# Slots of one run of 32 pixels, and a ScalarE copy that walks channels outside

## The chip, the cores and the metric

The kernel runs on one core of one Trainium2 chip. The metric is device time in microseconds (us) of one execution; the median of a few executions is given. The inputs and the output lie in the chip's memory (HBM); the work tensors lie in SBUF (128 partitions) and in the eight PSUM banks.

## What is computed

Two layers act on an image tensor x of 8 images of 256 x 256 pixels with 64 channels, all in float32. Each layer normalizes x by groups of two channels, takes a few low frequencies of a 2-D Fourier transform, multiplies them by complex 64 x 64 matrices, transforms back and adds the result to x.

```
x = x + _L0_conv_ref(_gn(x), L0_conv_w_real, L0_conv_w_imag)        # 12 x 12 modes of fft2
x = x + _L1_conv_ref(_gn(x), L1_conv_kernel_re, L1_conv_kernel_im)  # 32 x 17 modes of rfftn
```

Since every step but the normalization is linear, the modes of both layers can be found from one forward transform of x and from its sums, and one inverse transform gives all that is added to x.

## The kernel before

The kernel has three stages.

**Forward.** Each image is 16.8 MB (8 DMAs of 1024 KB for each of two halves). It is loaded into `ring`, which fills 128 KB of every partition and holds exactly one image in SLOTS = 8 slots. A slot is 2 MB: for each of two height halves (`ht`, 128 image rows, one in each partition) it holds 32 pixels of 64 channels. In the kernel before, these 32 pixels are two runs of 16: one from the left half of the image row and one from the right half (`wf`). `load_x` (L294) issues two DMAs for a slot, one per `ht`, on the queue of SyncE (SP). All loads and all stores of the kernel are issued there, in program order.

TensorE multiplies the image rows by a basis of 34 columns (`row_product`, L369, 16 tiles per image of 8 pixels from each of the slot's two runs, each tile in one of the four PSUM banks 0 to 3). ScalarE copies each product to `rows_f` (`store_rows`, L640). There it lies channel by channel, with WH + EXTRA*WT = 152 pixels per channel, so neighbouring pixels of a channel are 4 bytes apart and neighbouring channels 608 bytes apart. In PSUM a product lies pixel by pixel, so neighbouring channels are 4 bytes apart and neighbouring pixels 256 bytes. TensorE then transposes `rows_f` four channels at a time (`turn_group`, L385, 16 groups), ScalarE stores these (`store_turned`, L647), and the product over the width follows (`column_piece`, `turn_back`, `complex_modes`). The transposes of image b-1 are interleaved with the row products of image b, by an order written out by hand (TURN_TILES, PIECES_AT, BACK_TURN_AT, MODES_AT). In this order ScalarE puts off the copies of tiles 3 and 4 until tile 5, where it does them one after another.

VectorE computes per-channel statistics of each image straight from `ring` (`statistics`, L807, 32 instructions for each half of the ring, slots 0 to 3 and 4 to 7). SP issues the loads of the next image for slots 0 to 3 once the statistics of the first half are done (L308) and the row products have used the slots (L306), and the same for slots 4 to 7.

**Mixing.** The weights of layer 0 (`w_re`, `w_im`, rows of 36,864 bytes, 64 partitions each) are loaded when the last transposes are done, and the modes are multiplied by them (L492). Then 34 chunks of the kernels of layer 1, in rows of 512 bytes, are loaded, turned and multiplied (L538).

**Inverse.** Image by image, TensorE transforms back over the width (L583), ScalarE stores that to `z` (L765), TensorE transforms back over the height (`rows_tile`, L597, 64 tiles per image), and VectorE adds each tile to x in the ring (`add_field`, L993). `write_out` (L336) stores the sum; once a slot's store is complete, SP loads the next image's pixels into it (L294). The ring still holds the last image when this stage begins, so 8 images are stored and 7 loaded. For the slot order of the pixels to agree, the constants `cols_in` (width basis, forward) and `cols` (width basis, back) are built on the host.

Of the kernel before, what the change touches and what calls it, by code (L numbers as in the profile page):

```python
# [26 lines left out]
B, H, W, C = 8, 256, 256, 64  # L27
P = 128
HT = H // P
WF, WH = 2, W // 2  # L30
M0 = 12
MR, NR = 17, 17
# [7 lines left out]
SLOTS = 8  # L40
WS = WH // SLOTS
SLOT = HT * WF * WS * C
WT = 8
# [40 lines left out]
HALVES = HALF + HB  # L84
# [24 lines left out]
def constants():  # L109

    early, late = np.zeros((P, EARLY_W)), np.zeros((P, LATE_W))

    def put(t, where, name, value, row=0):
        a, w = where[name]
        value = value.reshape(value.shape[0], -1)
        t[row:row + value.shape[0], a:a + value.shape[1]] = value

    m, n, h = np.arange(MR), np.arange(NR), np.arange(H)
    angle = 2 * np.pi * ((h[:, None] * m[None, :]) % H) / H
    basis = np.stack([np.cos(angle), np.sin(angle)], -1)  # L120
    put(early, EARLY, "rows", basis.reshape(HT, P, MR, 2).transpose(1, 0, 2, 3))
    column_basis = basis.reshape(WF, P, NR, 2).transpose(1, 0, 3, 2)
    put(early, EARLY, "cols_in", np.stack([column_basis, np.roll(column_basis, -EXTRA * WT, axis=0)], 1))
    eye, none = np.eye(C), np.zeros((C, C))
    blocks = {"turn": [[none, -eye], [eye, none]], "flip": [[eye, none], [none, -eye]],
              "flipturn": [[none, eye], [eye, none]], "minus_j": [[none, eye], [-eye, none]]}
    for name, b in blocks.items():
        put(early, EARLY, name, np.block(b).T)
    put(early, EARLY, "place_re", np.hstack([0.5 * eye, none]))
    put(early, EARLY, "place_im", np.hstack([none, 0.5 * eye]))  # L130
    put(early, EARLY, "place_conj", np.hstack([none, -0.5 * eye]))
    pair = np.kron(np.eye(G), np.ones((2, 2))) / (2 * NPIX)
    put(early, EARLY, "pair", np.block([[pair, pair], [pair, pair]]))
    put(early, EARLY, "pair_top", np.block([[pair, pair], [none, none]]))
    put(early, EARLY, "spread", np.tile(np.kron(np.eye(G), np.ones((1, 2))), (1, 2)) / (2 * NPIX))
    put(early, EARLY, "ones", np.ones((P, 1)))
    put(early, EARLY, "eps", np.full((P, 1), EPS))
    top = np.repeat([1.0, 0.0], C)[:, None]
    put(early, EARLY, "minus_n_top", -NPIX * top)
    put(early, EARLY, "two_top", 2 * top)  # L140
    put(late, LATE, "ident", np.eye(P))
    back = np.zeros((P, BACK_W))
    weight = np.where(n == 0, 1.0, 2.0)[:, None]
    for name, value in (("rows", basis.transpose(1, 2, 0).reshape(HB, H)),
                        ("cols", (basis.transpose(2, 1, 0) * weight).reshape(2 * NR, W))):
        for row in (0, HALF):
            put(back, BACK, name, value, row)
    return early.astype(np.float32), late.astype(np.float32), back.astype(np.float32)


def spectral_layers(nc, x, w_re, w_im, k_re, k_im, early_c, late_c, back_c, out):
    ctx = ExitStack()
    with ctx:
# [23 lines left out]
        banks = ctx.enter_context(nc.psum_tensor("banks", [P, 8, BANK], F32))  # L177
# [10 lines left out]
        xs = ring[:, :].rearrange("p (s ht wf w c) -> p s ht wf w c", s=SLOTS, ht=HT, wf=WF, w=WS)  # L188
# [3 lines left out]
        def part(a, w, rows=P):  # L192
            return arena[0:rows, a:a + w], a + w


        rows_f, at = part(0, C * (WH + EXTRA * WT), HALVES)
        rows_t, at = part(at, 2 * HB * C)
        cols_t, at = part(at, ML * 2 * C, HALVES)
        cols_f, at = part(at, 2 * MR * NR)
        bn, at = part(at, 2 * G * 6)  # L200
        sqa, at = part(at, 2 * G * 2)
        sqb, at = part(at, 2 * G * 2)
        sumsq, at = part(at, B * G)
        assert at <= arena.shape[1]
        rows_f = rows_f.rearrange("k (c w) -> k c w", c=C)
# [49 lines left out]
        x_loaded = [sem(f"x_loaded{s}") for s in range(SLOTS)]  # L255
        banks_cleared = sem("banks_cleared")
        rows_done, rows_stored = sem("rows_done"), sem("rows_stored")
# [17 lines left out]
        field_done, added = sem("field_done"), sem("added")  # L275
        stored = [sem(f"stored{s}") for s in range(SLOTS)]

        x_dram = x.rearrange("b (ht p) (wf s w) c -> b s ht p wf (w c)", p=P, wf=WF, s=SLOTS)
        out_dram = out.rearrange("b (ht p) (wf s w) c -> b s ht p wf (w c)", p=P, wf=WF, s=SLOTS)
        k_dram = [k.rearrange("x y i j -> (x y i j)").rearrange("(k g p ej) -> k p g ej", g=KG, p=P, ej=2 * C)  # L280
                  for k in (k_re, k_im)]

# [3 lines left out]
        @block.sync  # L286
        def _(sp):
            a = EARLY["rows"][1]
            sp.dma_start(early[:, 0:a], early_c[:, 0:a]).then_inc(row_basis_loaded, 16)

            def load_x(b, s):
                for ht in range(HT):
                    src = x_dram[bass.ds(b, 1), s, ht].rearrange("b p wf n -> p (b wf) n")
                    sp.dma_start(xs[:, s, ht].rearrange("p wf w c -> p wf (w c)"), src).then_inc(x_loaded[s], 16)  # L294

            load_x(0, 0)
            load_x(0, 1)
            sp.dma_start(early[:, a:], early_c[:, a:]).then_inc(consts_loaded, 16)
            sp.dma_start(late[:, :], late_c).then_inc(consts_loaded, 16)
            for s in range(2, SLOTS):  # L300
                load_x(0, s)
            sp.dma_start(back[:, :], back_c).then_inc(back_loaded, 16)
            with sp.Fori(1, B) as b:
                for s in range(SLOTS):

                    sp.wait_ge(rows_done, (b - 1) * TILES + 2 * s + 2)  # L306
                    if s % 4 == 0:
                        sp.wait_ge(stats_done, (b - 1) * TILES + 2 * s + 2)  # L308
                    load_x(b, s)


            sp.wait_ge(turned, B * GROUPS)
            for rows, w in ((slice(0, C), w_re), (slice(C, P), w_im)):
                sp.dma_start(w0v[rows], w.rearrange("c o m n -> c o (m n)")).then_inc(w0_loaded, 16)

            def load_k(k, i):
                for ri in range(2):
                    src = k_dram[ri][k] if isinstance(k, int) else \
                        k_dram[ri][bass.ds(k, 1)].rearrange("k p g ej -> p (k g) ej")
                    sp.dma_start(rawv[:, i, :, ri].rearrange("p g e j -> p g (e j)"), src).then_inc(k_loaded[i], 16)  # L320


            sp.wait_ge(y0_done, 5)
            load_k(0, 0)
            load_k(1, 1)
            with sp.Fori(1, CHUNKS // 2) as kk:
                for i in range(2):
                    sp.wait_ge(regrouped_act, (kk - 1) * 2 + i + 1)
                    sp.wait_ge(regrouped_dve, (kk - 1) * 2 + i + 1)
                    load_k(2 * kk + i, i)  # L330

            def write_out(b, s, k):
                for ht in range(HT):
                    sp.wait_ge(added, k * FT + (s * HT + ht + 1) * (FT // SLOTS // HT))
                    dst = out_dram[bass.ds(b, 1), s, ht].rearrange("b p wf n -> p (b wf) n")
                    sp.dma_start(dst, xs[:, s, ht].rearrange("p wf w c -> p wf (w c)")).then_inc(stored[s], 16)  # L336

            def image(k, b, again):
                for s in range(SLOTS):
                    write_out(b, s, k)  # L340
                    if again and s >= 2:
                        sp.wait_ge(stored[s - 2], k * 32 + 32)
                        load_x(k, s - 2)
                if again:
                    for s in (SLOTS - 2, SLOTS - 1):
                        sp.wait_ge(stored[s], k * 32 + 32)
                        load_x(k, s)

            image(0, B - 1, True)
            with sp.Fori(1, B - 1) as k:  # L350
                image(k, k - 1, True)
            image(B - 1, B - 2, False)
            for s in range(SLOTS):
                sp.wait_ge(stored[s], B * 32)
# [279 lines left out]
        def _(act):  # L634
            def store_rows(b, odd, t, reused):
                act.wait_ge(rows_done, b * TILES + t + 1)
                if reused and t == EXTRA:
                    act.wait_ge(turned, b * GROUPS)
                at = t + TILES if odd and t < EXTRA else t
                nc.scalar.copy(rows_f[:, :, at * WT:(at + 1) * WT].rearrange("k c w -> k w c"),  # L640
                               banks[0:HALVES, t % 4, :].rearrange("k (w c) -> k w c", c=C)).then_inc(rows_stored, 1)

            def store_turned(b, g, reused):
                act.wait_ge(turned, b * GROUPS + g + 1)
# [386 lines left out]
```

## Time and profile before

| | us |
|---|---|
| median of 3 runs (1230.52 to 1233.24) | 1230.94 |
| the profiled execution, its own time | 1221.34 |
| its span in the trace | 1219.5 |
| forward stage, in the trace | 0 to about 376 |
| mixing stage | about 376 to 590 |
| inverse stage | about 590 to 1219.5 |

The trace gives for each engine when it is busy and what it waits for. The share of the DMA engines is the mean over the core's 16, and can go a little above 1.0 where packets overlap. SPq is the sequencer of SyncE, which issues the DMAs.

### The profile page before, as it was taken

What the parts mean: (1) busy time and instruction counts of PE and PEld (TensorE: products, weight loads), DVE (VectorE), ACT (ScalarE), POOL (GpSimd) and SP (SyncE); (2) the same over time, 40 slices, a digit from 0 to 9 for tenths busy, and PEclk for the clock granted to TensorE, in tenths of its full rate; (3) what the DMA queues carried; (4) which work ended last, traced back from release to release, by engine and by line L of the source; (5) the groups of instructions that cost most, each with busy time, mean ns of one, the idle gap of its engine ahead of it and who ended that gap; (6) DMA issues with size and microseconds to landing.
All of it is one profiled execution on the core that took longest, in us unless ns stands there. A gap on an engine that the chain in (4) does not pass through costs nothing.

```text
span 1219.5 us, 23710 instructions
## 1 busy us (share of the span) xinstructions
PE 1002.4 (82%) x9050; PEld 583.3 (48%) x9050; DVE 737.4 (60%) x1289; ACT 491.3 (40%) x592; POOL 9.5 (1%) x6
## 2 busy tenths in 40 slices
PE   5699999999996869997898987788788767877760
PEld 1144343443444869997555544444444334444430
DVE  1988988988986044443567764465465444654560
ACT  3477777776775014443333422323223123122100
POOL 0000000000000020000000000000000000000000
PEclk9999999999999879997799987878778788888785
DMA  9999999999986035550499999999999999999998
GB/s 355 369 409 362 358 388 382 361 368 403 363 325 136 20 87 157 169 157 17 161 372 394 414 417 419 419 421 419 407 415 396 407 405 400 406 415 408 409 417 342
DMA packets 136773, 410.07 MB, mean 336 GB/s; under 512 B 7200, under 2 KB 42144, under 8 KB 136608
## 3 DMA queue, kind: packets, MB, share of 16 engines
q1 hardware_dynamic: 136736, 409.54, 86.8%
q8 instruction: 28, 0.46, 0.2%
q14 instruction: 9, 0.07, 0.0%
HBM read 275.29 MB, written 134.22 MB: 336 GB/s over the span
## 4 chain that ended last, share of the span: by engine, by line
DMA 35%; PE 27%; SPq 18%; DVE 13%; issue 2%; ACT 2%; DVEq 0%; ACTq 0%
DMA ring<-in_x 21%; DMA out<-ring 12%; SPq L294 11%; DVE arena L807 9%; SPq L336 7%; PE banks L538 6%; PE banks L597 5%; PE banks L369 4%; PE banks L583 3%; PE banks L521 3%; PE banks L492 3%; DMA arena<-in_L_conv_w_imag 2%; DVE ring L993 2%; PE banks L385 1%; PE banks L527 1%
## 5 line engine op out<-in xcount | busy, mean ns | idle before, releaser
L993 DVE TENSOR_TENSOR ring<-ring,banks 128x512 f32<-128x512 f32 x512 | 322.3, 683 | 271.3 <-DMA ring<-in_x 165.8
L597 PE MATMUL banks<-z,back 64*128 64x512 f32 x1024 | 355.6, 754 | 113.7 <-DVE ring L993 94.8
L807 DVE BATCH_NORM_STATS2 arena<-ring 128x6 f32<-128x512 f32 x512 | 305.3, 678 | 62.2 <-DMA ring<-in_x 62.2
L765 ACT COPY z<-banks 128x512 f32<-128x512 f32 x128 | 131.8, 1029 | 390.7 <-PE banks L583 390.7
L369 PE MATMUL banks<-ring,early 128*34 128x512 f32 x1024 | 250.2, 613 | 36.2 <-DMA ring<-in_x 34.2
L597 PEld LDWEIGHTS banks<-z,back 64*128 64x128 f32 x1024 | 140.5, 220 | 195.2 <-DVE ring L993 142.3
L640 ACT COPY arena<-banks 98x512 f32<-98x512 f32 x128 | 179.4, 1465 | 80.9 <-PE banks L369 80.4
L583 PEld LDWEIGHTS banks<-back,qs 64*34 64x34 f32 x4096 | 132.9, 118 | 111.5 <-issue 109.7
L583 PE MATMUL banks<-back,qs 64*34 64x64 f32 x4096 | 153.1, 231 | 1.6 <-ACT qs L757 1.6
L369 PEld LDWEIGHTS banks<-ring,early 128*34 128x34 f32 x1024 | 66.2, 113 | 162.8 <-issue 99.6
L647 ACT COPY arena<-banks 128x272 f32<-128x272 f32 x128 | 70.1, 683 | 25.9 <-PE banks L385 25.9
L538 PE MATMUL banks<-arena 128*64 128x64 f32 (+3 forms) x1088 | 69.5, 222 | 0.0
L538 PEld LDWEIGHTS banks<-arena 128*64 128x64 f32 x1088 | 66.3, 138 | 4.1 <-issue 0.2
L385 PEld LDWEIGHTS banks<-late,arena 98*128 98x128 f32 x512 | 46.1, 144 | 41.4 <-issue 20.0
L385 PE MATMUL banks<-late,arena 98*128 98x98 f32 x512 | 55.5, 257 | 1.6 <-ACT arena L640 1.5
L757 ACT COPY qs<-banks 34x512 f32<-34x512 f32 (+1 forms) x40 | 38.4, 989 | 38.5 <-PE banks L567 38.3
L924 DVE TENSOR_TENSOR arena<-xm,small 128x128 f32<-128x128 f32 x34 | 9.9, 292 | 52.5 <-PE banks L538 52.5
L521 PE MATMUL banks<-late,arena 128*128 128x128 f32 x272 | 38.9, 288 | 1.0 <-ACT arena L722 1.0
L728 ACT COPY arena<-banks 128x512 f32<-128x512 f32 x34 | 21.3, 627 | 45.5 <-PE banks L521 44.3
L492 PE MATMUL banks<-arena 128*64 128x64 f32 (+3 forms) x288 | 32.1, 280 | 8.2 <-DMA arena<-in_L_conv_w_imag 8.2
L398 PE MATMUL banks<-arena,early 128*34 128x512 f32 (+1 forms) x160 | 37.2, 528 | 1.3 <-ACT arena L647 1.3
L492 PEld LDWEIGHTS banks<-arena 128*64 128x64 f32 x288 | 32.0, 204 | 8.9 <-DMA arena<-in_L_conv_w_imag 8.9
(92 smaller groups left out, 367.7 us busy)
## 6 DMA issues: line engine op xcount, KB each, us to landing
ring<-in_x SPq DMA_DIRECT2D x240, 1024.0 KB, 14.6
out<-ring SPq DMA_DIRECT2D x128, 1024.0 KB, 16.7
arena<-in_L_conv_kernel_re SPq DMA_DIRECT2D x34, 256.0 KB, 2.9
arena<-in_L_conv_kernel_im SPq DMA_DIRECT2D x34, 256.0 KB, 3.2
arena<-in_L_conv_w_real SPq DMA_DIRECT2D x1, 2304.0 KB, 14.7
arena<-in_L_conv_w_imag SPq DMA_DIRECT2D x1, 2304.0 KB, 25.6
early<-in_early_c SPq DMA_DIRECT2D x1, 710.0 KB, 12.5
back<-in_back_c SPq DMA_DIRECT2D x1, 256.0 KB, 16.4
```

Of the source, the lines that this page charges most:

```text
L294: sp.dma_start(xs[:, s, ht].rearrange("p wf w c -> p wf (w c)"), src).then_inc(x_loaded[s], 16)
L336: sp.dma_start(dst, xs[:, s, ht].rearrange("p wf w c -> p wf (w c)")).then_inc(stored[s], 16)
L369: last = nc.tensor.matmul(banks[half * HALF:half * HALF + HB, t % 4], row_basis[:, ht], xs[:, t // 2, ht, half, (t % 2) * WT:(t % 2 + 1) * ...
L385: last = nc.tensor.transpose(banks[:, 4 + g % TURN_BANKS, j * P:j * P + HALVES], rows_f[:, g * CG + j, odd * EXTRA * WT:odd * EXTRA * WT + ...
L492: last = nc.tensor.matmul(banks[0:C, 3 + t, (a - f0) * 2 * B:(f + 1 - f0) * 2 * B], w0v[:, :, f], xs0f[:, a:f + 1], start=True, stop=True)
L538: last = nc.tensor.matmul(banks[0:C, 6 + i, a * 2 * B:(f + 1) * 2 * B], ktv[:, i, f], xstv[:, i, a:f + 1], start=True, stop=True)
L583: last = nc.tensor.matmul(banks[half * HALF:half * HALF + HB, ZBANKS[n % 4], c * PW:(c + 1) * PW], qsv[0:KROWS, zg * ZG + c, :], inverse_b ...
L597: nc.tensor.matmul(banks[:, 4 + t % 4, :], inverse_basis("rows", half, ht * P, P), zv[half * HALF:half * HALF + KROWS, j % 2, w_at:w_at + ...
L640: nc.scalar.copy(rows_f[:, :, at * WT:(at + 1) * WT].rearrange("k c w -> k w c"), banks[0:HALVES, t % 4, :].rearrange("k (w c) -> k w c", ...
L765: nc.scalar.copy(zg_view[:, j % 2, zg * ZG:(zg + 1) * ZG, :], banks[:, ZBANKS[n % 4], :].rearrange("p (o w) -> p o w", o=ZG)).then_inc(z_s ...
L807: last = nc.vector.bn_stats(bnv[:, hf, g, :], xpos[:, hf, g])
L993: v.tensor_tensor(dst, dst, banks[:, 4 + t % 4, :].rearrange("p (w c) -> p w c", c=C), ALU.add).then_inc(added, 1)
```

## The change

A slot now holds one run of 32 adjacent pixels (the ring, its views and all sizes in SBUF stay). The first 16 pixels of the run take the place of the left half's 16, the other 16 that of the right half's. In HBM the source and the destination of a slot's DMA are therefore rows of 8192 contiguous bytes in place of pairs of rows of 4096 bytes; a DMA still moves 1024 KB over 128 partitions, and there are as many of them, in the same order. The width bases are permuted to match, on the host (`width_basis`); their shape stays. In `store_rows` both sides of the copy are walked with the channel outside and the 8 pixels inside: the writes are runs of 8 floats (32 bytes), the reads from PSUM step by 256 bytes. Number, order and waits of the instructions stay on every engine.

```
@@ constants
+    width_basis = basis.reshape(SLOTS, WF, WS, NR, 2).transpose(1, 0, 2, 3, 4).reshape(W, NR, 2)
-    column_basis = basis.reshape(WF, P, NR, 2).transpose(1, 0, 3, 2)
+    column_basis = width_basis.reshape(WF, P, NR, 2).transpose(1, 0, 3, 2)
...
-                        ("cols", (basis.transpose(2, 1, 0) * weight).reshape(2 * NR, W))):
+                        ("cols", (width_basis.transpose(2, 1, 0) * weight).reshape(2 * NR, W))):
@@ spectral_layers
-        x_dram = x.rearrange("b (ht p) (wf s w) c -> b s ht p wf (w c)", p=P, wf=WF, s=SLOTS)
-        out_dram = out.rearrange("b (ht p) (wf s w) c -> b s ht p wf (w c)", p=P, wf=WF, s=SLOTS)
+        x_dram = x.rearrange("b (ht p) (s n) c -> b s ht p (n c)", p=P, s=SLOTS)
+        out_dram = out.rearrange("b (ht p) (s n) c -> b s ht p (n c)", p=P, s=SLOTS)
@@ load_x
-                    src = x_dram[bass.ds(b, 1), s, ht].rearrange("b p wf n -> p (b wf) n")
-                    sp.dma_start(xs[:, s, ht].rearrange("p wf w c -> p wf (w c)"), src).then_inc(x_loaded[s], 16)
+                    src = x_dram[bass.ds(b, 1), s, ht].rearrange("b p n -> p (b n)")
+                    sp.dma_start(xs[:, s, ht].rearrange("p wf w c -> p (wf w c)"), src).then_inc(x_loaded[s], 16)
@@ write_out
-                    dst = out_dram[bass.ds(b, 1), s, ht].rearrange("b p wf n -> p (b wf) n")
-                    sp.dma_start(dst, xs[:, s, ht].rearrange("p wf w c -> p wf (w c)")).then_inc(stored[s], 16)
+                    dst = out_dram[bass.ds(b, 1), s, ht].rearrange("b p n -> p (b n)")
+                    sp.dma_start(dst, xs[:, s, ht].rearrange("p wf w c -> p (wf w c)")).then_inc(stored[s], 16)
@@ store_rows
-                nc.scalar.copy(rows_f[:, :, at * WT:(at + 1) * WT].rearrange("k c w -> k w c"),
-                               banks[0:HALVES, t % 4, :].rearrange("k (w c) -> k w c", c=C)).then_inc(rows_stored, 1)
+                nc.scalar.copy(rows_f[:, :, at * WT:(at + 1) * WT].rearrange("k c w -> k c w"),
+                               banks[0:HALVES, t % 4, :].rearrange("k (w c) -> k c w", c=C)).then_inc(rows_stored, 1)
```

## Rows read from the trace of the kernel before

**Rows 1.** The page: busy shares, then 40 slices of 30.5 us

```profile
PE 1002.4 (82%) x9050; PEld 583.3 (48%) x9050; DVE 737.4 (60%) x1289; ACT 491.3 (40%) x592; POOL 9.5 (1%) x6
DMA  9999999999986035550499999999999999999998
GB/s 355 369 409 362 358 388 382 361 368 403 363 325 136 20 87 157 169 157 17 161 372 394 414 417 419 419 421 419 407 415 396 407 405 400 406 415 408 409 417 342
```

**Rows 2.** The chain that ended last, 98 to 163 us (start, length, what)

```profile
98.69 19.18 DMA ring<-in_x
...
117.99 15.32 DVE arena L807 x26
...
133.42 3.66 DVE arena L807 x6
...
137.28 0.54 SPq L294
...
143.49 19.45 DMA ring<-in_x
```

**Rows 3.** Stretches: length, busy us (instructions) by engine, then PEclk, DMA share, GB/s

```profile
98.00:143.00 45.00, 44.17 (x250) 18.74 (x251) 39.21 (x68) 34.60 (x42) 0.00 (x0) 1.00 0.97 376
64.00:90.00 26.00, 25.63 (x148) 12.07 (x148) 21.93 (x40) 19.74 (x25) 0.00 (x0) 1.00 1.02 409
137.00:140.00 3.00, 3.00 (x15) 1.49 (x12) 1.65 (x4) 2.72 (x2) 0.00 (x0) 1.00 0.42 91
```

**Rows 4.** The same columns, in the inverse stage

```profile
620.00:1180.00 560.00, 450.37 (x4771) 256.42 (x4772) 319.57 (x526) 149.55 (x148) 0.00 (x0) 0.84 1.02 410
1190.00:1210.00 20.00, 0.00 (x0) 0.00 (x0) 0.00 (x0) 0.00 (x0) 0.00 (x0) 0.50 1.03 421
940.00:950.00 10.00, 7.79 (x132) 4.77 (x126) 3.40 (x6) 4.04 (x4) 0.00 (x0) 1.00 1.02 372
```

**Rows 5.** The same columns, where other row lengths than 4096 bytes move

```profile
455.00:550.00 95.00, 95.00 (x1245) 90.67 (x1244) 46.41 (x118) 43.16 (x87) 0.00 (x0) 1.00 0.55 161
17.00:20.00 3.00, 2.54 (x12) 0.47 (x8) 0.00 (x0) 2.30 (x3) 0.00 (x0) 1.00 1.01 378
8.00:11.00 3.00, 0.49 (x2) 0.22 (x4) 0.00 (x0) 0.00 (x0) 0.00 (x0) 1.00 1.01 399
```

**Rows 6.** DMA issues by line: count, KB each, median us to landing

```profile
ring<-in_x SPq DMA_DIRECT2D x240, 1024.0 KB, 14.6
out<-ring SPq DMA_DIRECT2D x128, 1024.0 KB, 16.7
```

**Rows 7.** ScalarE's copies by line: ns min/median/max, first and last start us, forms

```profile
L640 ACT COPY arena<-banks x128: 1417/1437/1567, 14.2 to 366.8; 98x512 f32<-98x512 f32 x128
L656 ACT COPY arena<-banks x24: 259/586/716, 83.7 to 381.0; 98x512 f32<-98x512 f32 x16, 34x128 f32<-34x128 f32 x8
L673 ACT COPY xm<-banks x16: 649/682/735, 98.0 to 385.5; 128x272 f32 x12, 128x272 f32<-128x272 f32 x4
L765 ACT COPY z<-banks x128: 1012/1028/1072, 572.8 to 1155.7; 128x512 f32<-128x512 f32 x128
```

**Rows 8.** Timeline of the last image's forward stage (start, length, instructions)

```profile
324.73 1.91 PE L369 MATMUL banks<-ring,early 128*34 128x512 f32 x8 [0.59 <-DMA ring<-in_x]
...
342.72 6.59 ACT L640 COPY arena<-banks 98x512 f32<-98x512 f32 x5
344.25 1.91 PE L369 MATMUL banks<-ring,early 128*34 128x512 f32 x8 [0.27 <-ACT arena L640]
...
361.85 18.57 DVE L807 BATCH_NORM_STATS2 arena<-ring 128x6 f32<-128x512 f32 x31 [1.87 <-DMA ring<-in_x]
...
368.32 7.29 PE L385 MATMUL banks<-late,arena 98*128 98x98 f32 x64 [1.53 <-ACT arena L640]
```

**Rows 9.** Timeline of SP's queue at the end of the inverse stage

```profile
1165.76 38.72 SPq L336 DMA_DIRECT2D out<-ring  x16
```

## The prediction

> **What bounds the kernel now.** I read the page's slices first. The DMA engines are busy in every slice of the forward and of the inverse stage, while TensorE, VectorE and ScalarE have 82, 60 and 40 per cent [rows 1]. That does not yet say that DMA is the bound, so I read each stage by stretches and by the chain of waits.
>
> In the inverse stage DMA is the bound, without a gap. From 620 to 1180 us its share is 1.02 and it moves 410 GB/s, with TensorE busy for 450 of 560 us and VectorE for 320 [rows 4]. At the very end, where no engine computes, it moves 421 GB/s [rows 4]. Between are dips, such as 372 GB/s in 940 to 950 us, at an unchanged share of 1.02 [rows 4]: the packets take longer there, the queue is not empty. SP issues the last sixteen stores in 38.72 us, 2.42 us each [rows 9]. At 421 GB/s 1.05 MB take 2.49 us, so SP is held back by the queue, not the reverse.
>
> The forward stage is a loop. The chain shows it: VectorE's statistics of one half of the ring run from 117.99 to 137.08 us (15.32 and 3.66 us and a small gap), SP issues the next loads for that half from 137.28, and the last of the eight lands at 143.49 + 19.45 = 162.94 [rows 2], where the statistics of that half begin again. The period is 163.06 - 117.99 = 45.1 us: 19.1 us of VectorE, and 25.9 us from the first issue to the last landing. Of these 25.9 us, 8 x 1.05 = 8.39 MB at 409 GB/s [rows 3] explain 20.5; the rest is start and end of the transfers. The other half of the ring runs the same loop, half a period later. In its pause the DMA rate falls to 91 GB/s for 3 us [rows 3]. So DMA is not quite full here (376 GB/s over a period [rows 3]), and of each image only one half's transfer lies on the loop.
>
> TensorE is the third party. In one period it is busy 44.2 us of 45 [rows 3]. In the last image it starts at 324.73, when data is there, and reaches the closing transposes at 368.32 [rows 8]: 43.6 us for an image, against a period of 45.1. It has 1.5 us of slack per image. ScalarE is busy 34.6 us of 45 [rows 3].
>
> **The change, part by part.**
>
> *DMA rows of 8192 bytes.* 240 loads and 128 stores of 1024 KB [rows 6] now consist of half as many packets, each twice as long. No trace row has such a packet, so I bound its time from both sides. One engine's time per packet is 16 x share x length / rate. For 4096 bytes: 16 x 1.02 x 4096 / 410 = 163.0 ns [rows 4]. For 512 bytes (the kernels of layer 1): 16 x 0.55 x 512 / 161 = 28.0 ns [rows 5]. A line through both has 37.7 ps per byte and 8.7 ns per packet. On that line 8192 bytes take 317.3 ns, against 2 x 163.0 = 326.0: 2.7 per cent less. That is the favourable end. The other end is nothing: the share above 1.0 says that packets overlap, so the 8.7 ns may already be hidden behind the next packet. Nothing in these two rows excludes a loss either; that is a rival below. I take the middle, 1.3 per cent, since part of the fixed time is hidden by an overlap that is there but small (2 per cent of the engine's time), and part not.
>
> The Trainium skill has a rule for this (DMA: Bandwidth & Descriptors, section Why small descriptors are slow): about 3 extra cycles per packet on an internal bus that moves 32 bytes a cycle. By it 4096 bytes take 131 cycles and 8192 bytes 259 in place of 262, 1.1 per cent less; the whole change would then give about 10 us. The trace has no row that separates these cycles.
>
> In the inverse stage the saturated stretch is 620 to about 1217 us, 597 us. 1.3 per cent of it is 7.8 us. The first 30 us of the stage, in which the queue is not full, stay.
>
> In the forward stage 1.3 per cent of the 20.5 us on the loop is 0.27 us a period, for 8 images 2.1 us. VectorE's 19.1 us do not change: it reads the same bytes at the same places of the ring. TensorE's slack of 1.5 us is more than 0.27, so it does not become the bound at this size (it would at a gain of 7 per cent).
>
> *The bases.* They are permuted on the host, with the same size. Cost nothing; nothing needs to cover them.
>
> *TensorE's operands.* `row_product` reads the same places of the ring, `rows_tile` writes the same. Nothing.
>
> *ScalarE's copy.* Contiguous copies give a base: 586 ns for 512 elements and 259 ns for 128 [rows 7], 0.85 ns per element. The copy of the row product has 512 elements, written 608 bytes apart, and takes 1437 ns [rows 7], 851 ns over the base, 1.66 ns per element. Writes 32 bytes apart (L673, 272 elements, 682 ns [rows 7], against 381 by the base) cost 1.1 ns per element more; 256 bytes apart (L765, 1028 ns [rows 7]) 0.86. After the change only every eighth write jumps: 64 jumps x 1.66 = 106 ns, so 0.69 us if the reads are free. The reads from PSUM now step by 256 bytes, which no copy here does. Below they cost nothing; above I price each like a 608-byte write, and get 0.69 + 0.85 = 1.54 us. I take 0.7 us: the nearest rows, on the same kind of copy, show the extra time where the writes jump. 16 copies x 0.74 us free ScalarE of 11.8 us per image.
>
> Beside it stands what the Trainium skill says in SBUF — State Buffer, section Door 1: The DMA port swizzle: SBUF has lines of 16 bytes, PSUM of 8, and access that leaves the line each time is slow, in PSUM for matmuls above all. Runs of 32 bytes are two full lines, as the change has it; for the reads the same rule speaks against it. By it the copy would come out nearer to 1.0 than to 0.7 us, and the sum below would stay.
>
> Little of that freed time is on the path. ScalarE is not the bound, and TensorE waits for data once per image anyway. What counts is the last image, behind which the chain runs through TensorE and ScalarE into the mixing stage: there TensorE waits 0.27 us at 344.25 for the first of five copies in a row, and about 0.8 us at the end for the last copy (the closing transposes wait 1.53 us in all for it [rows 8]; the copy gets 0.74 shorter). Together 1.1 us. It can't give much more, since the last data lands just before 361.85 [rows 8] and two row tiles and the modes still follow it. At the upper price of the copy this becomes a loss of about 0.2 us.
>
> **Sum.** 7.8 + 2.1 + 1.1 = 11.0 us. The profiled execution (1221.3 us) would go to 1210.3. Its time lies 9.6 us below the median of the runs shown, so I apply the same difference to the median: 1230.9 - 11.0 = 1219.9, that is 1220 us.
>
> **The rivals.**
>
> *A, the packets' fixed time is hidden anyway.* For it speaks the share above 1.0, and that 4096-byte packets reach 421 GB/s unhindered. Then only the 1.1 us at ScalarE stay: 1230 us, not to be told from no change.
>
> *B, the dips go too.* They take the mean from 421 to 410 GB/s [rows 4], 2.6 per cent. If they come from two streams (x and out) that change places in HBM every 4096 bytes, half as many changes could remove a good part. With all of them and the favourable packet price the inverse stage gains 5.3 per cent of 597, 32 us, and the forward stage 4; with half the dips and 1.3 per cent, 15.6 + 2.1 + 1.1 = 19 us, 1212 us. Against it: the dips come and go while the access pattern stays the same.
>
> *C, longer rows go slower (slower than before).* The only rows in the trace longer than 4096 bytes are not fast: while the constants with rows of 710 KB / 128 = 5.5 KB move (17 to 20 us) the rate is 378 GB/s, against 399 a little earlier [rows 5]. The mechanism would be that an engine stays on one partition and on one place of HBM for longer, and that a transfer ends with its slowest engine. Against it: a few rows of 512 bytes move in the same 3 us, and single microseconds scatter by as much. It decides from a rate 0.5 per cent lower on (3.8 us, less 1.1). At 1 per cent lower it costs 6.0 + 1.6, less 1.1: 6.5 us, 1237 us; at the 5 per cent of these rows it would be 1268 us.
>
> *D, the PSUM reads make the copy dear (slower than before).* In an image eight copies stand in TensorE's way (three in the tiles that carry three groups each, five in a row [rows 8]). TensorE's slack of 1.5 us is used up when a copy takes 0.19 us more than now, 1.62 us. With reads priced twice (586 + 2 x 851 = 2.29 us) it is 8 x 0.85 - 1.5 = 5.3 us per image, 42 us in all, less the 9.9 us of the DMA: 1263 us. Against it: nothing in the rows of this copy costs more than 1.66 ns per element over the base.
>
> *E, a deeper queue.* SP is held back by the queue [rows 9]. If it counts packets, it will hold twice the bytes. Landing times (14.6 and 16.7 us [rows 6]) would grow, the rate would not, since the engines are full either way. No time of its own; within the main case.
>
> **How the numbers follow.** Main case 0.50 (by itself 1212 to 1227 us), A 0.20, B 0.12, C 0.13, D 0.05. A measurement of this kernel can tell about 0.2 per cent, 2.5 us, from no change. The main case and B are faster: 0.62. A is within: 0.20. C and D are slower: 0.18. The range of 8 in 10 takes in the main case, A, most of B and the mild part of C: 1207 to 1235 us. It contains the favourable packet price: 16.1 + 4.4 + 1.1 = 21.6 us, 1209.
>
> **What would show it.** The packets of the x transfers twice as long and half as many. In the inverse stage a rate of about 415 GB/s at a share of 1.02 over 560 us in place of 410, and 425 or so at the end in place of 421. In the forward stage a period of 44.8 us in place of 45.1. ScalarE's row copy at 0.7 us. The time from the last data to the weights' load about 1 us shorter. The prediction is wrong if the rate does not move (A), if a stretch with longer rows has more or deeper dips (C), or if the copy is above 1.6 us and TensorE waits for it in every image (D).

## The result, and the profile after

The changed kernel takes 1200.62 us (median of 4 runs, 1193.98 to 1201.44), against 1230.73 us before: a ratio of 0.975 with a 95 per cent interval of 0.970 to 0.980. I had forecast 1220 (1207 to 1235). The direction was right and the size was not: the gain of 30 us is nearly three times the 11 us forecast. The profiled execution takes 1201.4 us, span 1199.7.

The page of the changed kernel, busy shares and the rate in slices of 30.0 us, against [rows 1]:

```profile
PE 996.8 (83%) x9050; PEld 574.7 (48%) x9050; DVE 737.9 (62%) x1289; ACT 389.9 (32%) x592; POOL 9.5 (1%) x6
GB/s 387 404 392 411 403 378 404 375 406 393 356 207 158 18 97 167 157 157 1 184 394 423 423 426 426 427 428 416 416 428 371 427 408 401 428 405 403 425 407 333
```

ScalarE has lost 101 us of busy time; VectorE is as before, and TensorE within 1.5 per cent. The slices of the forward stage (the first eleven) have mostly gone up, by far more than those of the inverse stage. The DMA issues (columns as in [rows 6]) and the count of packets:

```profile
DMA packets 89669, 410.07 MB, mean 342 GB/s; under 512 B 7200, under 2 KB 42144, under 8 KB 42400
ring<-in_x SPq DMA_DIRECT2D x240, 1024.0 KB, 15.1
out<-ring SPq DMA_DIRECT2D x128, 1024.0 KB, 20.8
```

The page of the kernel before counted 136773 packets, so the transfers of x and out have half as many. Stores now land after 20.8 us in place of 16.7: the queue holds more bytes (below, at rival E).

The timeline of the forward stage, at the points where VectorE's statistics of the first half begin for the first and for the last image, and where SP can request the weights:

```profile
25.52 1.88 DVE L809 BATCH_NORM_STATS2 arena<-ring 128x6 f32<-128x512 f32 x3 [20.36 <-DMA ring<-in_x]
...
324.79 1.88 DVE L809 BATCH_NORM_STATS2 arena<-ring 128x6 f32<-128x512 f32 x3 [0.37 <-issue]
...
358.91 0.56 SPq L316 DMA_DIRECT2D arena<-in_L_conv_w_real  x1
```

And the same three points in the kernel before:

```profile
28.65 3.66 DVE L807 BATCH_NORM_STATS2 arena<-ring 128x6 f32<-128x512 f32 x6 [23.50 <-DMA ring<-in_x]
...
340.90 0.69 DVE L807 BATCH_NORM_STATS2 arena<-ring 128x6 f32<-128x512 f32 x1 [3.52 <-DMA ring<-in_x]
...
375.63 0.54 SPq L314 DMA_DIRECT2D arena<-in_L_conv_w_real  x1
```

So the forward stage is 16.7 us shorter. 3.1 us of it are won before the first statistics, 13.0 us in seven periods of the loop ((340.90 - 28.65) / 7 = 44.6 us before, (324.79 - 25.52) / 7 = 42.75 after), and 0.6 us behind the last. One transfer of the chain after, against [rows 2]:

```profile
107.50 0.33 SPq L296
...
112.27 17.88 DMA ring<-in_x
```

From the first issue (107.50) to the last landing (130.15) it now takes 22.7 us, where it took 25.7 (137.28 to 162.94). This one is of the second half of the ring, the one of [rows 2] of the first. From the end of a half's statistics to their next start both halves took 25.9 to 26.0 us before; now the second takes 23.0 and the first 23.9. An issue takes 0.33 us in place of 0.54. The number of rows is not the reason: in e3 below a DMA has 256 rows of 4096 bytes, as many as before, and an issue takes 0.37 us.

The stretches (columns as in [rows 3]), first four of the changed kernel:

```profile
92.00:106.00 14.00, 14.00 (x84) 5.62 (x84) 14.00 (x24) 8.57 (x16) 0.00 (x0) 1.00 1.02 427
620.00:1180.00 560.00, 434.20 (x4700) 246.99 (x4694) 314.56 (x518) 144.24 (x142) 0.00 (x0) 0.86 1.01 416
720.00:760.00 40.00, 34.19 (x360) 19.52 (x358) 22.06 (x36) 12.15 (x12) 0.00 (x0) 0.85 1.01 426
1170.00:1190.00 20.00, 0.00 (x0) 0.00 (x0) 0.00 (x0) 0.00 (x0) 0.00 (x0) 0.50 1.01 428
```

then two of the kernel before that answer to the first and the third:

```profile
104.00:119.00 15.00, 15.00 (x102) 7.12 (x101) 10.56 (x20) 11.27 (x17) 0.00 (x0) 1.00 1.02 411
720.00:760.00 40.00, 33.44 (x260) 18.74 (x258) 23.77 (x42) 9.97 (x10) 0.00 (x0) 0.71 1.03 419
```

Pure loading in the forward stage runs at 427 GB/s, not 411 (3.9 per cent more). Where loads and stores mix it is 426 against 419 (1.7 per cent), and the stores at the end 428 against 421 [rows 4], 1.7 per cent too. The mean over the inverse stage is 416 against 410 [rows 4]; the dips have not gone.

In the two profiled executions only 3.1 us are won behind the request for the weights (1199.7 - 358.91 = 840.8 us, before 1219.5 - 375.63 = 843.9). Part of this is the draw: this profiled execution of the kernel before is 9.6 us under its median, and two kernels with the same row lengths have 849.4 and 852.1 us there (e1, e6 below). Against those two the changed kernel wins 9 to 11 us behind the request. Another part is the clock. Twelve products of the mixing stage (`64x384`, from 417.37 us) took 7.59 us in place of 4.13, most of them at the lower of TensorE's two levels, 1.2 GHz. The granted clock was 0.79 in 415 to 420 us and 0.50 in 420 to 425; in the stretches before that match, 432 to 437 and 437 to 442, it was 1.00 and 0.89. TensorE had been multiplying without a pause for 32 us in both. The change is not the cause: with rows of 8192 bytes e5 and e7 need 4.13 us for these products, and with rows of 4096 bytes e1 and e6 need 6.87 and 7.87.

### The profile page after: what moved, and what is told of

It is laid out like the page before. It is cut to its first block, busy times and chain, and to the rows that moved or that the text cites. A ratio compares the mean times of both kernels' runs of the same rounds, so it can differ in the third digit from the quotient of the medians.

```text
span 1199.7 us, 23710 instructions
## 1 busy us (share of the span) xinstructions
PE 996.8 (83%) x9050; PEld 574.7 (48%) x9050; DVE 737.9 (62%) x1289; ACT 389.9 (32%) x592; POOL 9.5 (1%) x6
## 4 chain that ended last, share of the span: by engine, by line
DMA 51%; PE 24%; DVE 12%; SPq 7%; issue 2%; ACT 1%; DVEq 0%; ACTq 0%
DMA out<-ring 36%; DMA ring<-in_x 13%; DVE arena L809 9%; PE banks L540 6%; SPq L296 4%; PE banks L371 4%; PE banks L599 4%; PE banks L523 3%; PE banks L494 3%; PE banks L585 2%; DMA arena<-in_L_conv_w_imag 2%; SPq L338 2%; DVE ring L995 1%; PE banks L387 1%; PE banks L529 1%
## 5 line engine op out<-in xcount | busy, mean ns | idle before, releaser
L371 PE MATMUL banks<-ring,early 128*34 128x512 f32 x1024 | 244.1, 608 | 24.9 <-DMA ring<-in_x 24.6
L585 PEld LDWEIGHTS banks<-back,qs 64*34 64x34 f32 x4096 | 129.6, 116 | 108.8 <-issue 106.9
L585 PE MATMUL banks<-back,qs 64*34 64x64 f32 x4096 | 149.5, 228 | 1.6 <-ACT qs L759 1.6
L371 PEld LDWEIGHTS banks<-ring,early 128*34 128x34 f32 x1024 | 62.2, 113 | 152.1 <-issue 117.3
L642 ACT COPY arena<-banks 98x512 f32<-98x512 f32 x128 | 73.1, 590 | 139.0 <-PE banks L371 139.0
L649 ACT COPY arena<-banks 128x272 f32<-128x272 f32 x128 | 67.7, 665 | 31.7 <-PE banks L387 31.7
L387 PEld LDWEIGHTS banks<-late,arena 98*128 98x128 f32 x512 | 45.7, 143 | 39.5 <-issue 19.1
## 6 DMA issues: line engine op xcount, KB each, us to landing
out<-ring SPq DMA_DIRECT2D x128, 1024.0 KB, 20.8
```

Of the source, the lines that this page charges most:

```text
L371: last = nc.tensor.matmul(banks[half * HALF:half * HALF + HB, t % 4], row_basis[:, ht], xs[:, t // 2, ht, half, (t % 2) * WT:(t % 2 + 1) * ...
L387: last = nc.tensor.transpose(banks[:, 4 + g % TURN_BANKS, j * P:j * P + HALVES], rows_f[:, g * CG + j, odd * EXTRA * WT:odd * EXTRA * WT + ...
L585: last = nc.tensor.matmul(banks[half * HALF:half * HALF + HB, ZBANKS[n % 4], c * PW:(c + 1) * PW], qsv[0:KROWS, zg * ZG + c, :], inverse_b ...
L649: nc.scalar.copy(rows_tv[:, :, :, g * CG:(g + 1) * CG].rearrange("w half k c -> w c half k"), banks[:, 4 + g % TURN_BANKS, :].rearrange("w ...
```

## The experiments

Theory after the result: the length of the DMA rows carries the gain, through a time per packet that I had halved, and the period of the forward loop holds both halves' transfers. Rivals: ScalarE's faster copy relieved the forward loop; the neighbouring place in HBM helps, not the length; fewer issues help.

**e1, the copy alone** (the kernel before with the new `store_rows`).

```
-   nc.scalar.copy(rows_f[...].rearrange("k c w -> k w c"), banks[...].rearrange("k (w c) -> k w c", c=C))
+   nc.scalar.copy(rows_f[...].rearrange("k c w -> k c w"), banks[...].rearrange("k (w c) -> k c w", c=C))
```

> The kernel before with the new walk of the row-product copy alone; slots stay two runs of 16 pixels. Theory T (the longer DMA rows carry nearly all of the gain): the copy takes 0.59 us as in the changed kernel, but the forward loop (45.1 us a period) stays at 44.5 to 45.1, and only 1 to 2 us are won at the end of the forward stage; ratio 0.997 to 1.000. Rival R (ScalarE and TensorE held the forward loop): the period falls to about 43 and 10 us or more are won, ratio 0.990 or less.

Measured: 0.999 (0.997 to 1.001). The copy fell from 1437 ns to about 590, and the period stayed, (341.51 - 28.80) / 7 = 44.7 us. Of the 106 us that ScalarE gains it spends 76 more waiting for TensorE (156.4 in place of 80.4 us before these copies). The rival falls.

**e2, the layout alone** (the changed kernel with the old copy).

> The changed kernel with the old walk of the copy (1437 ns): 8192-byte rows alone. Theory T: nearly the whole gain, but TensorE's own time for an image is 43.6 us with the slow copy, against 42.2 with the fast one, so the period cannot fall under 43.6 (changed kernel: 42.6 on average): 7 x 1.0 = 7 us less gain in the forward stage than the changed kernel has, ratio 0.980 to 0.985. Rival T2 (layout alone gives all): same as the changed kernel, 0.975. Rival R: ratio above 0.99.

Measured: 0.974 (0.969 to 0.979), the same as the changed kernel within the intervals. The period is (325.02 - 25.63) / 7 = 42.8 us. I had expected 0.980 to 0.985, and that is missed. The layout gives all that can be told, and my floor of 43.6 us for TensorE was none: with the same products and the same copy an image now takes less. The 43.6 us of [rows 8] held more than TensorE needs; that it was waits for the copies and for data is my reading.

**e3, loads in rows of 4096 bytes again** (new slots, new copy; each DMA takes one half of the runs, of both height halves).

```
-                for ht in range(HT):
-                    src = x_dram[bass.ds(b, 1), s, ht].rearrange("b p n -> p (b n)")
...
+                for h in range(WF):
+                    src = x_dram[bass.ds(b, 1), s, h].rearrange("b p ht n -> p (b ht) n")
...
```

> The changed kernel, its slots and its copy, but each load DMA moves one 16-pixel half of the runs of both height halves: rows of 4096 bytes again, as many DMAs, the stores keep 8192. Theory P (the packet length is what counts): the forward loop goes back to a rate of 409 GB/s and a period of 44 to 45 us, TensorE's faster copy notwithstanding; of the forward gain of about 16.7 us at most 4 stay, the inverse stage loses half of its rate gain; ratio to the kernel before 0.990. Rival L (it is the place in HBM: 8192 bytes next to each other in place of two 4096 bytes 32 KB apart): the time stays near the changed kernel's, 0.975 to 0.98.

Measured: 0.987 (0.984 to 0.990). The period goes back to (337.24 - 26.92) / 7 = 44.3 us, and the weights are requested at 372.8 us.

**e4, the changed kernel again**, on the chip of e1 to e3.

> The changed kernel once more, as the yardstick on the same chip: ratio 0.975 by all theories.

Measured: 0.972 (0.968 to 0.976). Its inverse stage has 416 GB/s, its period is (321.13 - 25.66) / 7 = 42.2 us: two executions of one kernel differ by 0.5 us a period.

**e5, stores in rows of 4096 bytes**, by the same edit in `write_out`, with one wait for the whole slot.

> The changed kernel with its 8192-byte load rows, but the stores in rows of 4096 bytes (one DMA per 16-pixel half of the runs, over both height halves, issued when the whole slot is added). The run with 4096-byte loads gave 0.987 to the kernel before, the changed kernel 0.972. Theory P (each packet of either direction costs a fixed time): the forward stage stays at the changed kernel's 359 us until the weights are requested, the inverse stage loses about 128 of its 240 x-transfers' gain; ratio 0.977 to 0.981. Rival Q (loads carry all of it): 0.972 to 0.974.

Measured: 0.982 (0.978 to 0.986). The weights are requested at 357.1 us, so the forward stage keeps its whole gain. The later start of the stores is not what costs: in e12 below they also wait for the whole slot, with rows of 8192 bytes (in one DMA), and it is no slower than the changed kernel.

**e6, loads and stores in rows of 4096 bytes**, both edits.

> The new slots and the new copy, but loads and stores both in rows of 4096 bytes. What is left against the kernel before is the place in HBM (the two 4096-byte rows of a slot are neighbours and go in two DMAs) and the copy. Theory P: 0.995 to 1.000, since only the packet length mattered. Rival L (neighbouring bytes in HBM help by themselves): 0.985 to 0.990. If P holds, forward loop periods of 44.5 to 45.1 us.

Measured: 0.995 (0.993 to 0.997). With rows of 4096 bytes, the neighbouring place and the new copy together are worth 0.5 per cent, 6 us. They come in the forward stage: the weights are requested at 369.9 us here and at 372.8 in e3, against 375.6 before and 376.6 in e1. Since e1 has the new copy too, these 3 to 7 us belong to the place in HBM or to the way the rows are dealt to the two DMAs of a slot; which of them is open. The rest goes with the row length, and the two directions add: loads 0.995 to 0.982 (1.3 per cent, 16 us; with long stores 0.987 to 0.972, 1.5 per cent), stores 0.995 to 0.987 (0.8 per cent, 10 us; with long loads 0.982 to 0.972, 1.0 per cent).

**e7, one load DMA of 2 MB per slot**, rows of 8192 bytes.

```
-                for ht in range(HT):
-                    src = x_dram[bass.ds(b, 1), s, ht].rearrange("b p n -> p (b n)")
...
+                src = x_dram[bass.ds(b, 1), s].rearrange("b p ht n -> p (b ht) n")
...
```

> The changed kernel with one load DMA of 2 MB per slot (rows of 8192 bytes) in place of two of 1 MB: half as many load issues, the same packets. Theory P (packets): no change against the changed kernel, 0.972 +- 0.002. Rival I (the issue of each DMA and its start and end cost time in the forward loop): the forward loop gets another 0.5 us or more shorter a period, 0.968 or less.

Measured: 0.971 (0.968 to 0.975), not to be told from the changed kernel. The period is (320.12 - 25.77) / 7 = 42.05 us.

**e8, load rows of 16384 bytes** (slots in pairs, 2 MB per DMA; a pair is loaded when both its stores are complete).

```
+        xs = ring[:, :].rearrange("p (s2 ht s1 wf w c) -> p s2 ht s1 wf w c", s2=SLOTS // 2, ht=HT, s1=2, wf=WF, w=WS)
...
+                    if again and s >= 3 and s % 2:
+                        sp.wait_ge(stored[s - 3], k * 32 + 32)
...
```

> A candidate: the ring's slots in pairs, so that a load moves rows of 16384 bytes (2 MB per DMA, half as many load DMAs); stores stay at 8192. Slots of a pair are loaded together, in the inverse stage when both stores are complete. Theory P: a fixed time per packet that gave about 3 per cent of the read rate from 4096 to 8192 gives half of that again, 1.5 per cent of the loads; TensorE's 42.2 us per image then bounds the forward loop, so 1 to 3 us there and 2 to 4 in the inverse stage, less what the coarser pairs cost: 0.968 to 0.973. Rival S (there is a ceiling at about 430 GB/s): 0.972 or a little more.

Measured: 0.985 (0.981 to 0.988), against 0.968 to 0.973 expected, and 1 per cent slower than the changed kernel. The period is (321.33 - 25.45) / 7 = 42.3 us, no worse, but the weights are requested only at 360.8 us, 39.5 behind the start of the last first-half statistics in place of 34.1; TensorE now waits for whole pairs. In the inverse stage SP waits for both stores of a pair before it loads, and the queue runs short of work. Such a stretch (columns as in [rows 3]):

```profile
1096.00:1100.00 4.00, 4.00 (x74) 2.45 (x72) 2.57 (x4) 1.91 (x3) 0.00 (x0) 1.00 0.85 299
```

From 1060 us on, six stretches of 4 us have a DMA share of 0.73 to 0.88; the changed kernel has none under 0.94 between 620 and 1188 us, and 1.01 and 426 GB/s in this one. Behind the request for the weights this kernel takes 849.9 us, the changed one 840.8. So the coarser hand-over, as I read these stretches, costs more than the longer rows give.

**e9, the transfers alone** (no computation, one execution; eight stages of three images, each with its own row form, loads and stores never mixed). Stretches inside the stages, in this order: loads of 4096 bytes far apart, of 4096 side by side, of 8192, of 16384; then stores likewise. The columns are length, POOL busy, PEclk, DMA share and GB/s.

> Transfers alone: no computation at all (every other part of the kernel is left out, out holds copied rows of x). Eight stages of three images (50 MB) each: loads in rows of 4096 bytes 32 KB apart, 4096 bytes side by side, 8192, 16384; then stores in the same four forms. 48 DMAs of 1 MB a stage (24 of 2 MB with 16384). Theory P (a fixed time per packet of about 5 ns): loads 409 to 413, 409 to 413, 423 to 427, 430 to 433 GB/s; stores 419 to 421, 419 to 421, 428, 431. Rival S (a ceiling at 428 GB/s or so): 16384 as 8192. Rival C (the load rate in the kernel is held down by the engines that work beside it): all loads at 420 or more, 4096 included.

```profile
20.00:120.00 100.00, 0.00 (x0) 1.00 1.03 410
140.00:240.00 100.00, 0.00 (x0) 1.00 1.03 410
270.00:360.00 90.00, 0.00 (x0) 1.00 1.01 422
380.00:480.00 100.00, 0.00 (x0) 1.00 1.01 429
510.00:610.00 100.00, 0.00 (x0) 1.00 1.02 406
640.00:740.00 100.00, 0.00 (x0) 1.00 1.02 404
760.00:860.00 100.00, 0.00 (x0) 1.00 1.01 420
890.00:970.00 80.00, 0.00 (x0) 1.00 1.01 429
```

One engine's wall time per packet is 16 x length / rate. Loads: 4096 bytes 159.8 ns, 8192 bytes 310.6, 16384 bytes 611.1. Doubling a row saves 2 x 159.8 - 310.6 = 9.0 ns, and the next doubling 2 x 310.6 - 611.1 = 10.1 ns. A fixed time of 9 to 10 ns per packet fits both. Both are about twice the 5 ns that I expected here. Stores save 10.8 ns (406 to 420 GB/s) and 13.1. But for stores of 4096 bytes I had expected 419 to 421 GB/s, as at the end of the kernel before, where only stores move at 421 [rows 4]; the stage has 406. The same last stretch of the changed kernel has 428 (above), where this stage has 420; a packet takes 155.7 ns there with 4096 bytes and 306.2 with 8192, a saving of about 5 ns. Why stores alone are slower in this run than at the end of the kernels is open, so the saving per doubled store row of 4096 bytes is known only as 5 to 11 ns. To the rates the place in HBM makes no difference (410 and 410, 406 and 404). The 410 GB/s for loads of 4096 bytes stand without any computation, so no other engine held the forward rate down.

**e10, e11, e12: five rounds on one chip**: e7's kernel, the changed kernel, and one with a single 2 MB DMA per slot in both directions.

> The candidate with one 2 MB load DMA per slot once more, in five rounds on the same chip as the changed kernel: 0.968 to 0.972 against the kernel before; if the issues cost anything, below the changed kernel's by 0.001 or more.

> The changed kernel in five rounds on the same chip as the candidates, as their yardstick: 0.972 to 0.975.

> The candidate with loads and stores in one 2 MB DMA per slot. A store then waits for the whole slot. If only packets count, as the candidate with loads alone, 0.968 to 0.972; if the later stores drain the queue, 2 to 5 us slower.

Measured: 0.971 (0.969 to 0.973), 0.973 (0.971 to 0.975), and 0.970 (0.967 to 0.972); medians 1195.3, 1199.7 and 1194.6 us. The candidates' medians lie 4 to 5 us below the changed kernel's, but the intervals overlap, so that they are faster than the changed kernel is likely and not shown. Against the kernel before both are clearly faster.

## Why the prediction was wrong

*The bound.* Right. DMA bounds the inverse stage, and the forward stage is a loop through DMA, SP and VectorE.

*The packet price* failed first. The line through 512 and 4096 bytes gave 8.7 ns per packet and 2.7 per cent. I halved it to 1.3, since a share above 1.0 showed overlap. With no computation the fixed time is 9 to 10 ns for loads, 2.9 per cent from 4096 to 8192 bytes (410 to 422 GB/s), so for loads the favourable end was the truth, and nothing of it was hidden. The overlap was already in the rates of both rows and in the line. The Trainium skill's 3 cycles a packet (DMA: Bandwidth & Descriptors, section Why small descriptors are slow) led to 1.1 per cent, and these runs do not agree: in e9 loads measure 2.9 per cent and stores 3.4, at the end of the kernels stores 1.7. In the inverse stage, where loads and stores mix, 1.7 per cent appear (419 to 426), near my 1.3. There the term was small by a quarter: 1.7 per cent of 597 us is 10 us, against 7.8. That the halving came out nearly right there is luck: its reason was the hidden overlap.

*The forward term* failed most: 2.1 us predicted, and 16.7 us came in the two profiles. Two steps were wrong. The rate of pure loading rose by 2.9 per cent (e9) to 3.9 (in the kernel), not by 1.3. And I let only one half's transfer of 20.5 us shrink and held all else of the period fixed, because the chain shows one half. At 2.9 to 3.9 per cent that gives 0.6 to 0.8 us a period. Measured are 1.9 in the two profiles, and 1.7 between e6 (44.1) and e5 (42.35), whose forward stages differ only in how the loads are cut into rows. So one half's transfer at these rates is not all that shrinks; this much is shown.

My reading of it is that both halves' transfers count, since both go through the same DMA engines, which are busy 97 per cent of the period [rows 3]. The second half's statistics before stand here:

```profile
138.42 19.07 DVE L807 BATCH_NORM_STATS2 arena<-ring 128x6 f32<-128x512 f32 x32 [1.35 <-DMA ring<-in_x]
```

They end at 157.5 us and release this half's loads, while the first half's last load lands only at 162.94: the second half waits for the engines. Both transfers, 41 us of the 44.6, at 2.9 to 3.9 per cent give 1.2 to 1.6 us a period. This fits and is argued, not shown: the first half's loads come after a pause of the engines (53 GB/s in 138 to 139 us) and do not wait for the second's. What is left, 0.1 to 0.7 us a period, lies at the start and end of the transfers, which I had taken as fixed: after the pause, 140 to 146 us had 382 GB/s before, and 131 to 137 us have 418 after. The runs do not say why; e7, with half as many issues, has a period of 42.05 us, little under the 42.2 to 42.75 of the changed kernel.

The row length does not carry all of the forward gain either. With long load rows the weights are requested at 355.8 to 360.9 us (the changed kernel, e2, e4, e5), with neighbouring rows of 4096 bytes at 369.9 and 372.8 (e6, e3), with rows 32 KB apart at 375.6 and 376.6 (the kernel before, e1). Of the 3.1 us before the first statistics 1.6 to 1.7 come with the neighbouring rows (27.04 and 26.92 us, against 28.65). I had no term for this.

*VectorE, the bases, TensorE's operands.* Nothing, as predicted for VectorE (737.9 us busy against 737.4). The other two have no run of their own.

*ScalarE's copy.* The reasoning was right, the price even lower. The copy's row after, against [rows 7]:

```profile
L642 ACT COPY arena<-banks x128: 585/585/635, 12.0 to 351.0; 98x512 f32<-98x512 f32 x128
```

585 ns is the contiguous price (586 [rows 7]). The 64 jumps of the writes and the reads from PSUM 256 bytes apart cost nothing here. The expectation from the Trainium skill's lines of 8 and 16 bytes (SBUF — State Buffer, section Door 1: The DMA port swizzle) holds for the writes: here runs of 32 bytes, two full lines, cost nothing extra. Its line on PSUM, stated for matmuls above all, does not carry over to ScalarE's reads: they cost nothing at 256 bytes apart. The copy's term of 1.1 us is neither shown nor refuted: e1 gives 0.1 per cent, which can't be told from nothing.

*The base* is no part of the error. The profiled execution was 9.6 us below the median, and I took the gain off the median too. It only makes the gain in the inverse stage look small when the two profiles are compared.

*The rivals.* A fell (e3, e5). B fell: 416 against 426 GB/s in the changed kernel is as deep a loss to dips as 410 against 419. The measured gain lies between B's two cases (32 + 4 us and 19 us), but not for B's reason. C fell for rows of 8192 and 16384 bytes: single dips are deeper in the changed kernel (342 GB/s in 920 to 930 us, before 372 in 940 to 950), but those of e6 with 4096-byte rows are deeper still (319); the low rate over the 5.5 KB rows came from elsewhere. D fell with the copy's price. E happened and cost nothing that shows: SP issues the last sixteen stores in 30.97 us,

```profile
1145.42 30.97 SPq L338 DMA_DIRECT2D out<-ring  x16
```

before in 38.72 [rows 9]. When the last is issued, 1199.7 - 1176.4 = 23 us of transfers are left in place of 15: the queue holds more bytes, half as much again and not twice as much.

## What to carry to other kernels

Where DMA engines are full, price a packet by a line through two row lengths in the trace, and take the line as it stands: here it said 8.7 ns per packet and engine, and loads alone measured 9 to 10, at every length from 4096 to 16384 bytes. For stores and for the mixed stage the saving was between half of that and all of it. Count every transfer that goes through the nearly full engines in a period, not only the one on which the chain runs: one half alone explained at most 0.8 of 1.7 us. A longer row pays only as long as the hand-over stays as fine: 16384-byte rows moved faster (429 GB/s alone) and the kernel got slower.

## What was not expected of the hardware

A ScalarE copy of 512 floats takes 585 ns with reads from PSUM 256 bytes apart and writes in runs of 32 bytes, the same as contiguous; single floats 608 bytes apart took 1437. Loads alone reach 429 GB/s with 16384-byte rows and stores alone 429. Where both mix, 4096-byte rows reach 419, more than loads alone (410); stores alone had 406 in e9 and 421 at the end of the kernel. The dips in the later images (351 GB/s in 900 to 910 us of the changed kernel, at a share of 0.99) come in every kernel that computes, in e6 in 1000 to 1010 us, and in none of the stages of e9. But these differ in two things: they have no computation, and they never mix loads and stores. The cause was not tried.
